# Layer 1's keys and values computed among layer 0's scores, the third weight scale behind the maxima, the last tile in pieces

### Which function is being tuned?

```python
# x: (16, 256, 256), ctx: (16, 256, 192), 16 heads of 16; LN = layernorm over the last axis
x = x + xattn0(LN(x), ctx)      # q, k, v with biases; softmax(q k^T / 4) v; output projection
x = x + ffn0(LN(x))             # fp4_linear: activations and weights (704 x 256) quantized
                                # in blocks of 16: scale = max|x| / 6, grid of 8 values
                                # silu(gate) * up -> quantized -> down
x = x + xattn1(LN(x), ctx)      # no projection; queries of masked rows give a uniform softmax
x = x + ffn1(LN(x))             # x to 8-bit integers by act_scale, ternary weights, bias
```

### Which lines change?

- Layer 1's keys, and the values of both sequences, are computed among layer 0's scores at steps 4 to 7; the values of sequence 1 and both keys stood in the FFN before. Some `keep_busy` calls go, others come (ahead of the FFN's products, and as `pass_time`, which takes a shared bank of its own).
- The scale of the third weight is computed behind the last of layer 0's maxima; Pool takes that weight up only after the second weight's products and the bias.
- The quantization of the last hidden tile is done in two pieces (512 and 192 columns), and its down product goes piece by piece, with layer 1's first scores in between. Layer 1's first maxima stand between the steps of the last query norm.
- The maxima of layer 1's second sequence are sent in groups of 4, 2 and 2 pairs, and the last eight heads' output has a bank of its own. The final norm of that sequence goes tile by tile.
- Layer 0's lag is 7 steps and not 8. Pool's passes over a weight (1536 columns) go in eight pieces instead of four.

```diff
-GROUP = (4, 4)
+
+GROUPS = {(0, 0): (4, 4), (0, 1): (4, 4), (1, 0): (4, 4), (1, 1): (4, 2, 2)}
...
-LAG = (8, 7)
-PIECES = 4
-
...
+LAG = (7, 7)
+PIECES = 8
+
...
+def group_due(l, n):
+
+    if 2 <= n < B * NP + 2:
+        b, p = divmod(n - 2, NP)
+        f = group_at(l, b, p, last=True)
+        if f is not None:
+            return b, f
+    return None
...
+    between()
...
@@ -314,15 +339,22 @@
                     pe.wait_ge(sem(f"v_ready{l}{b}"), 1)
                 for j in range(4):
                     wait_read(pe, f"T{l}{b}{4 * g + j}")
-                if G >= 2 and G % 2 == 0:
+                dst = bank(O_BANK)
+                if (l, b) == (1, 1) and g >= 2:
+                    if g == 2:
+                        take_bank(pe, "V")
+                    dst = bank_of("V")
+                elif G >= 2 and G % 2 == 0:
 
...
-                if (n - 1) % GROUP[l] == 0 and GROUP[l] < n <= B * NP + 1:
-                    p = n - 1 - GROUP[l]
-                    max_t(l, p // NP, p % NP // GROUP[l])
+                if group_due(l, n):
+                    max_t(l, *group_due(l, n))
...
+            def last_down(between):
+
+                name = "DN11"
+                for part, chunks in enumerate(PARTS):
+                    pe.wait_ge(sem("hq_ready1"), part + 2)
+                    transpose_part(f"H1{part}1", [hq[:, 1, c * P:(c + 1) * P] for c in chunks])
+                    if part == 1:
+                        between()
+                    wait_read(pe, f"H1{part}1")
+                    if part == 0:
+                        take_bank(pe, name)
+                    for c in chunks:
+                        last = nc.tensor.matmul(bank_of(name)[:, 0:C], hqT[:, c, P:2 * P], w_dn[:, c, :],
+                                                start=(c == 0), stop=(c == IC - 1))
+                filled(last, name)
...
+            keep_busy(56)
...
+            attend(0, 4)
+            pe.wait_ge(sem("loaded_kv1"), 16)
+            features("k10", w_kv1, ctxT[0], (CK, CK))
+            attend(0, 5)
+            features("k11", w_kv1, ctxT[1], (CK, CK))
+            attend(0, 6)
+            tokens("v10", ctxT[0], w_kv1, (CK, CK), C)
+            attend(0, 7)
+            tokens("v11", ctxT[1], w_kv1, (CK, CK), C)
+            for n in range(8, 10):
                 attend(0, n)
-                keep_busy(12)
-            attend(0, 8)
-            pe.wait_ge(sem("loaded_kv1"), 16)
-            tokens("v10", ctxT[0], w_kv1, (CK, CK), C)
-            for n in range(9, 13):
+                keep_busy(8)
+            for n in range(10, 13):
                 attend(0, n)
-                if n < 11:
-                    keep_busy(8)
             for n, p, k in ((13, 0, 0), (14, 0, 1), (15, 1, 0), (16, 1, 1)):
                 weight_t(0, p, k)
                 attend(0, n)
...
             attend(0, 20)
-            project_t(0)
-            attend(0, 21)
             project(0)
-            for n in range(22, 24):
+            for n in range(21, 23):
                 attend(0, n)
             weight_t(1, 0, 0)
             weight_t(1, 0, 1)
-            attend(0, 24)
+            attend(0, 23)
             weight_t(1, 1, 0)
             weight_t(1, 1, 1)
-            attend(0, 25)
+            attend(0, 24)
+            pass_time("N0", 24)
             o_rows(0, 1)
+            keep_busy(10)
             input_t(0, 0)
+            keep_busy(8)
             gates_ups(0, 0)
             project_t(1)
             input_t(1, 0)
...
             hidden_t(0, 0)
+            keep_busy(10)
             down(0, 0)
             input_t(0, 1)
             gates_ups(0, 1)
-            tokens("v11", ctxT[1], w_kv1, (CK, CK), C)
             input_t(1, 1)
+            keep_busy(16)
             hidden_t(1, 0)
+            keep_busy(10)
             down(1, 0)
             gates_ups(1, 1)
-            features("k10", w_kv1, ctxT[0], (CK, CK))
             hidden_t(0, 1)
             query1(0)
             query1_features(0)
             down(0, 1)
-            features("k11", w_kv1, ctxT[1], (CK, CK))
-            hidden_t(1, 1)
-            down(1, 1)
+            last_down(lambda: attend(1, 0))
+            attend(1, 1)
+            pe.wait_ge(sem("o_bank_read"), 4)
             late_query(0)
-            pe.wait_ge(sem("o_bank_read"), 4)
             keep_busy(8)
+            attend(1, 2)
             late_query_features(0)
-            attend(1, 0)
+            attend(1, 3)
+            late_query(1)
             keep_busy(8)
-            late_query(1)
-            attend(1, 1)
+            attend(1, 4)
             late_query_features(1)
-            attend(1, 2)
-            for n in range(3, 7):
-                keep_busy(8)
-                attend(1, n)
-            for n in range(7, 11 + LAG[1]):
+            for n in range(5, 11 + LAG[1]):
                 if n < 10:
                     keep_busy(8)
...
+            for n in range(11 + LAG[1], 17 + LAG[1]):
                 attend(1, n)
+            for t in range(T):
+                integers_t(t, 0)
+            attend(1, 17 + LAG[1])
+            for t in range(T):
+                linear(t, 0)
+            pass_time("N3", 4)
             o_rows(1, 1)
-            for b in batches:
-                for t in range(T):
-                    integers_t(t, b)
-                    linear(t, b)
+            pass_time("N4", 32)
+            for t in range(T):
+                integers_t(t, 1)
+            for t in range(T):
+                linear(t, 1)
 
         @block.sync
         def _(sp):
...
             fill_late(0, (0, 2), 0)
...
-                for f in range(NP // GROUP[1]):
-                    load_max(1, b, f)
...
-                                     bank(O_BANK).rearrange("p (g n) -> p g n", g=2), ACT.Copy
+                src = bank_of("V") if (r, half) == (3, 1) else bank(O_BANK)
+                nc.scalar.activation(oT[:, 2 * half:2 * half + 2, :], src.rearrange("p (g n) -> p g n", g=2), ACT.Copy
                                      ).then_inc(sem("o_bank_read"), 1)
+                if (r, half) == (3, 1):
+                    act.wait_ge(sem("o_bank_read"), 8)
+                    act.sem_inc(sem(f"bank_read{at('V') % SHARED}"), 1)
 
             def copy_max(l, b, f):
...
+            load("kv1", w_kv1[0:CK, :, :], wkv1_t.rearrange("(c p) n -> p c n", p=CK))
             parts_hi("k", 0, 1)
             parts_hi("q", 0, 1)
             values_in(0, 0)
             whole = I // P * P
             load("up", nat["up"][:, 0:IC - 1, :], w_up[0:whole, :].rearrange("(c p) n -> p c n", p=P))
             load("up", nat["up"][0:I - whole, IC - 1, :], w_up[whole:I, :])
-            load("kv1", w_kv1[0:CK, :, :], wkv1_t.rearrange("(c p) n -> p c n", p=CK))
-            load("pj", w_pj[:, :, :], proj_w.rearrange("(c p) n -> p c n", p=P))
-            load("pb", pb[:, :], proj_b.partition_broadcast(P))
             weight_step(0)
             act.wait_ge(sem("down_padded"), 1)
             load("down", nat["down"][:, :, 0:I], w_down.rearrange("(c p) n -> p c n", p=P))
...
+            load("pb", pb[:, :], proj_b.partition_broadcast(P))
             values_in(0, 1)
-            for n in range(5, 9):
+            parts_hi("k", 1, 0)
+            attend(0, 5)
+            parts_hi("k", 1, 1)
+            attend(0, 6)
+            values_in(1, 0)
+            attend(0, 7)
...
+            attend(0, 24)
             quantized(0, 0)
             for c in range(2):
                 silu_of(0, c, 0)
@@ -874,27 +949,27 @@
             quantized(0, 1)
             for c in range(2):
                 silu_of(0, c, 1)
-            values_in(1, 1)
             quantized(1, 1)
             hidden(1, 0)
             for c in range(2):
                 silu_of(1, c, 1)
-            parts_hi("k", 1, 0)
             hidden(0, 1)
...
             for t in range(T):
                 late_query(t)
                 late_query_hi(t)
+            attend(1, 5)
             late_query_fill()
-            for n in range(GROUP[1] + 1, 18 + LAG[1]):
+            for n in range(6, 17 + LAG[1]):
                 attend(1, n)
-            for b in batches:
-                for t in range(T):
...
-            weight_blocks(2, "down")
             weight_products(1)
             for b in batches:
                 biased(b)
+            weight_blocks(2, "down")
...
@@ -993,8 +1068,9 @@
             inverse_deviation("Q", 0)
             for t in range(T):
                 inverse_deviation("Q", 1, t)
...
@@ -1066,13 +1142,16 @@
                 read(nc.vector.tensor_tensor(lo, bank_of(name)[:, 0:2 * P].rearrange("p (m n) -> p m n", m=2), hi,
                                              ALU.subtract), name)
 
-            def weight_scale(n, name):
+            def weight_amax(n, name):
 
                 dve.wait_ge(sem(f"loaded_{name}"), 16 if n == 2 else 32)
                 dve.wait_ge(sem("down_padded" if n == 2 else "pad_zeroed"), 1 if n == 2 else 2)
```

(194 more changed lines are left out.)

38 lines of the change are left out of this document (19 added, 19 removed).

### Where does the old version spend its time?

How to read it: one execution, slowest core, us unless ns; L and a number is a source line. 1 busy time by engine, 2 the same in 40 slices (tenths; PEclk the granted TensorE clock), 3 DMA queues, 4 the chain that set the end, 5 groups by cost and what they waited for, 6 DMA issues and landing times.

```text
span 190.5 us, 3244 instructions; the slowest of 8 cores (184.2 to 190.5 us)
## 1 busy us (share of the span) xinstructions
PE 147.2 (77%) x1140; PEld 96.5 (51%) x1140; DVE 135.8 (71%) x300; ACT 75.9 (40%) x146; POOL 55.1 (29%) x82
## 2 busy tenths in 40 slices
PE   5679997479699798498966797979699767776512
PEld 5558775254334454356645476668486433332301
DVE  2256895976967506864979898859838998867483
ACT  2022443057368879202420003131512058789201
POOL 8031428996997697000010000100001000001010
PEclk9999999655858999859999699999979999999995
DMA  4963389910000000000000000003231200000011
GB/s 102 232 177 85 96 202 222 281 32 2 0 9 0 2 3 0 0 3 0 0 0 0 2 0 3 0 14 100 52 83 30 57 1 7 2 5 3 0 55 55
DMA packets 14194, 9.13 MB, mean 48 GB/s; under 512 B 3745, under 2 KB 13729, under 8 KB 14178
## 3 DMA queue, kind: packets, MB, share of 16 engines
q1 hardware_dynamic: 10352, 5.38, 11.6%
q10 hardware_dynamic: 3826, 3.54, 7.5%
HBM read 5.18 MB, written 0.52 MB: 30 GB/s over the span
## 4 chain that ended last, share of the span: by engine, by line
PE 35%; DVE 33%; issue 8%; DMA 8%; ACT 6%; POOL 6%; ACTq 1%; DVEq 0%; SPq 0%
PE banks L265 14%; DVE negmax L1095 9%; PE banks L231 5%; DMA nat_up<-in_L_ffn_w_up 4%; PE banks L250 4%; PE banks L323 3%; DMA w_kv<-in_L_xattn_kv_b 3%; ACT probs L751 3%; PE banks L287 2%; POOL wf L937 2%; PE banks L304 2%; DVE w_amax L1075 2%; POOL w_quantized L950 2%; DVE f L73 2%; DVE grid L74 2%
## 5 line engine op out<-in xcount | busy, mean ns | idle before, releaser
L1095 DVE TENSOR_REDUCE negmax<-banks 128x2 f32<-128x512 f32 x64 | 39.8, 682 | 7.3 <-PE banks L287 7.2
L751 ACT ACTIVATE probs<-banks 128x512 f32<-128x512 f32 x64 | 34.2, 599 | 22.6 <-PE banks L304 22.3
L265 PE MATMUL banks<-w_gu,f_qT 128*128 128x352 f32 x64 | 24.5, 543 | 4.5 <-DVEq L1152 3.0
L456 PE MATMUL banks<-ident 128*128 128x128 f16 x240 | 20.2, 244 | 2.0 <-POOL ident L966 2.0
L265 PEld LDWEIGHTS banks<-w_gu,f_qT 128*128 128x128 f32 x64 | 14.2, 227 | 13.6 <-issue 6.8
L456 PEld LDWEIGHTS banks<-ident 128*128 128x128 f16 x240 | 16.5, 111 | 6.5 <-issue 4.2
L323 PE MATMUL banks<-probs,v_aug 128*32 128x256 f32 x256 | 18.0, 400 | 1.9 <-ACT oT L781 1.0
L287 PE MATMUL banks<-k_stack,q_stack 48*128 48x256 f16 x128 | 14.2, 304 | 5.3 <-DVE negmax L1095 3.8
L304 PE MATMUL banks<-q_stack,k_stack 50*128 50x256 f16 x128 | 13.3, 298 | 6.1 <-DVE negmax L1095 4.6
L265 PE MATMUL banks<-w_dn,w_quantized 128*128 128x256 f32 x48 | 12.9, 426 | 2.8 <-ACT w_quantized L661 2.8
L905 POOL TENSOR_TENSOR rstd_Q<-var_eps_Q,minus_half 128x1 f32<-128x1 f32 (+1 forms) x3 | 1.8, 599 | 43.7 <-DVE var_eps_Q L1021 43.7
(11 more groups left out here) (132 smaller groups left out, 247.0 us busy)
## 6 DMA issues: line engine op xcount, KB each, us to landing
k_stack<-k_parts SPq DMA_DIRECT2D x24, 64.0 KB, 2.5
q_stack<-q_parts SPq DMA_DIRECT2D x13, 64.0 KB, 2.6
nat_gate<-in_L_ffn_w_down ACTq DMA_DIRECT2D x1, 704.0 KB, 11.2
nat_gate<-in_L_ffn_w_gate SPq DMA_DIRECT2D x1, 640.0 KB, 9.4
nat_up<-in_L_ffn_w_up ACTq DMA_DIRECT2D x1, 640.0 KB, 5.7
xr<-in_x SPq DMA_DIRECT2D x2, 256.0 KB, 7.2
out<-y SPq DMA_DIRECT2D x4, 128.0 KB, 1.7
w_kv<-in_L_xattn_kv_w ACTq DMA_DIRECT2D x2, 192.0 KB, 9.4
```

Source lines behind the costliest of these rows:

```text
L265: last = nc.tensor.matmul(dst, a(c), b(c), start=(c == chunks[0]), stop=(c == chunks[-1]))
L456: nc.tensor.matmul(bank(O_BANK)[:, 0:P], ident16[:, :], ident16[:, :], start=True, stop=True)
L751: read(nc.scalar.activation(probs[:, h % 8, :], bank_of(name), ACT.Exp, scale=SCALE), name)
L1095: read(nc.vector.tensor_reduce(negmax[l][b][:, :, j, p], bank_of(name).rearrange("p (t k) -> p t k", t=T), AX_X, ALU.max, negate=True), name)
```

### How fast was the old version?

| | before |
|---|---|
| median time | 192.68 us |
| profiled execution: its time; span of the slowest core | 192.28 us; 190.5 us |
| TensorE busy | 147.2 us (77%) |
| VectorE busy | 135.8 us (71%) |
| ScalarE busy | 75.9 us (40%) |
| Pool busy | 55.1 us (29%) |
| chain that ended last | PE 35%, DVE 33%, issue 8%, DMA 8%, ACT 6%, POOL 6% |

### What was expected?

No engine bounds the whole span: VectorE's maxima, quantization and exponentials bind by stretch, with TensorE stalls in layer 0. Terms +2 - 2.4 - 1 - 2.5 - 1 - 1.5 = -6.4 take 192.7 to 186.3 us; predicted 186.5, range 181.5 to 190.5.

### What happened to the run time?

Run time went up by 4.5%.

The changed kernel took 200.7 us (median of 4 runs, 198.36 to 203.71) against 192.55 us for the kernel before beside it: a ratio of 1.0453, 95% interval 1.0359 to 1.0547. It is slower, outside the predicted range and on the other side. Two of its four runs had one die disturbed; the ratio leaves those out.

What follows compares the result with a forecast made beforehand.

Steps and rivals of the forecast that it cites:

- added 2 us at the start of the FFN: FFN start: Pool's norm about 5 us later, about 3 back from a faster clock, so the FFN starts 2 us behind.
- took 8.4 us off behind it: Behind the FFN's start: gains of 2.4 (key product), 1 (down product), 2.5 (maxima), 1 (exponentials) and 1.5 us (tail).
- I count Pool's norm 4 us later, plus some 2 us if an eighth costs more than half a quarter: about 5.: First FFN norm: third multiplication (3.23 us) waits for the last maxima, second scale comes later; loss about 5 us.
- The prediction's own way to the other side: Pool's eighths: fixed cost over 1 us on each of nine passes, norm 14 us later, 196 us; over 2% slower 0.08.
- The matmuls added ahead should bring the faster clock, about 3 back: First FFN gates: 16 matmuls took 7.75 us at granted clock 0.5; added matmuls ahead regain about 3 us.
- just before the first FFN norm needs it: End of layer 0's attention: Pool's weight work was taken to end just ahead of the first FFN norm.
- The cut of the key part: FFN: key product leaves; VectorE no longer idles 1.75 us nor spends 0.69 on its part; gain 2.4 us.
- Layer 1's attention: 3.5 us forecast: Layer 1: maxima fill waits and end about 2.5 us earlier; two pairs behind the last group gain exponentials 1 more.
- The tail: 1.5 us forecast: From 178.90 on, 9.5 us of VectorE: loses the other sequence's results and waits less, 1.5 us gained.

### Why was the prediction wrong?

**The main cause: Pool's weight work, which stands ahead of the first FFN norm, ended later, and the FFN waited for it.** The prediction added 2 us at the start of the FFN and took 8.4 us off behind it. On the slowest core the norm's inverse deviation moved from 74.28 to 83.83 us, 9.55 us, only 1.5 us came back behind it, and the span grew by 8.0. With Pool's pieces put back to quarters and nothing else, the kernel took 192.31 us instead of 200.7, a ratio to the kernel before of 1.0102 and not 1.0453. With the third weight's scale and multiplication put back and the eighths kept, the ratio was 1.0175. The kernel before with eighths alone became 2.56% slower (interval 1.18 to 3.93%).

The 9.55 us by the two Pool timelines: Pool takes up the second weight 3.05 us later (39.59 against 36.54), since its scale stands behind more maxima (no run tried this part alone); nine passes in eighths take 36.30 us and not 30.95, 5.35 us; before the third weight Pool idles for 3.26 us, new; two other waits shrink, 1.44 us to none and 2.70 to 2.07 us. Sum: 3.05 + 5.35 + 3.26 - 1.44 - 0.63 = 9.6.

**The step that failed first: "I count Pool's norm 4 us later, plus some 2 us if an eighth costs more than half a quarter: about 5."** The norm came 9.55 us later. The mechanism was named, the size was half of it. The eighths were taken at 1 to 2 us over nine passes, with no row for their price. Half a quarter of 0.81 us is 0.40; the eighths came every 0.47 us (3.79 us for eight), 0.6 us more a pass. The prediction's own way to the other side, a fixed cost of "over 1 us" a pass, a norm 14 us later and 196 us, named the same mechanism and oversized it; its chance of being over 2% slower was 0.08. That its 196 us lies nearer to the measured time is in part luck: the norm came 9.55 us later and not 14, and the gains behind it failed.

**What it did not see: VectorE shut out by Pool.** The third scale was put behind a small VectorE instruction of 0.17 us. Beside Pool's unbroken eighths it took 3.1 to 6.5 us on all eight cores, and on each it ended within 0.05 us of Pool's run. So the scale came when Pool had nothing left to do: the 3.26 us. With quarters the instruction took at most 0.94 us, and with eighths in the old order 0.59 us. With quarters Pool's idle time was gone on the slowest core and on three others; on four cores the late place alone still cost 1.18 to 3.26 us. The Trainium skill, page "SBUF — State Buffer", section "Who interferes with whom", says that this kind of VectorE instruction can, where its operands allow it, use a port pair shared with GpSimd, and that whichever engine issues second then blocks for the other's whole instruction. The quarters agree: the instruction took at most 0.94 us beside Pool instructions of 0.70 to 0.88 us. The eighths go past it: behind the Pool instruction that was running, four to eleven more went first.

**"The matmuls added ahead should bring the faster clock, about 3 back": 0.6 came.** The first 16 took 7.16 us instead of 7.75 on the slowest core (6.4 instead of 7.7 on the median one). The added matmuls ended at 78.4 us, and TensorE then stood idle for 10.42 us, since the norm was late. That is not the whole reason: with quarters and the third weight early, where the norm came at 74.91 us, the 16 still took 7.03 us on the slowest core and 6.3 on the median one, and without the added matmuls 7.1. So they are worth about 0.8 us, and the term was too large by itself.

**Why Pool mattered so much.** The prediction let Pool end "just before the first FFN norm needs it", so the norm had no slack. The change even made VectorE ready sooner: with quarters and the third weight early it had the variance at 67.2 us on the slowest core, against 73.5 in the kernel before, and then waited 7.70 us for Pool. Ending the attention sooner could bring nothing while Pool's chain stayed as long.

**The gains: right on some cores, lost on the one that counts.** 8.4 us were forecast behind the norm. The cut of the key part was exact: the hidden product follows the query norm 0.65 us later instead of 3.09, 2.4 us as forecast. From the norm to the last result went by 113.3 us before, on the slowest core, and 106.1 us on the fastest core after, 7.2 less, but 111.8 on the slowest, 1.5 less; the medians are 113.2 and 108.8. That core, alone of the eight, ran its last full query product at half clock, 3.65 us and not 1.97, and VectorE, which now takes the query part in the middle of the quantization, stood 2.39 us for it. With quarters and the third weight early the kernel still took 1.0076 of the time before; the core that kept 2.4 GHz there ended at 183.5 us, the one that dropped twice at 189.4. More matmuls without a reader, where TensorE waits in the FFN, brought that product to 1.97 us on all cores. The ratio was then 0.9988 (interval 0.993 to 1.0045), which overlaps with the interval without them (1.0005 to 1.0148), so a gain in time is not shown.

**Layer 1's attention: 3.5 us forecast, 0.** It took 37.4 us before and 37.7 after on the median core. It took 35.7 and 35.8 us on two cores, which held 2.4 GHz (granted 1.00) from 151 to 161 us, where five others were granted 0.78 to 0.86; the slowest core kept it there but was granted 0.88 behind it, and took 37.2 us. So the changes to the maxima are worth some 1.7 us at most, and only there; no run tried them alone. Why the clock drops in layer 1 is open: with more added matmuls upstream the stretch took 38.5 us, with fewer 39.5.

**The tail: 1.5 us forecast, 1.0 measured** (9.4 to 8.4 us), with the other sequence's results out of the chain.

### What carries over to other kernels?

Before cutting an engine's work into smaller pieces, ask what the pieces overlap: where the consumer waits for all of them anyway, the cut buys nothing and costs the fixed part of every instruction. Read the last engine to finish ahead of a wide join with its whole queue: as long as it sets the end, making the others ready sooner brings nothing. The order within that queue counts as well, since work put in front of a norm's one small instruction is paid in full. And an instruction that feeds a busy engine back should not stand behind one that this engine can shut out.

Sum a change's gains on the slowest core, not on a mean one: here they were 7.2 us on one core and 1.5 on another, and the time is the slowest's.

### What did the runs show of the hardware?

- A Pool TENSOR_TENSOR over 128 partitions came every 0.81 us at 384 columns and every 0.47 us at 192 (3.23 us for four, 3.79 for eight): worked out from both, 0.14 us of it do not depend on the columns.
- Back-to-back Pool instructions of 0.47 us can keep a VectorE TENSOR_SCALAR waiting for the whole run: 3.13 to 6.47 us for 0.17 us of work on eight of eight cores. Waits of this length occurred only in this kernel. Why the same eighths in another order let it in after 0.59 us was not tried; there Pool's own eight products took up to 5.41 us and not 3.79.
- Cores with the same program and nearly the same start differed in granted clock, 1.00 or 0.80 in the stretch of the query product and 1.00 or 0.57 in layer 1; the spans of these two cores of one run were 5.9 us apart.
